# Edge slices of a graph attention kernel: without overlap, with a carry from slice to slice

## The edit

Slices of 1920 places follow each other without overlap, 105 of them. A node that reaches over a slice's end is finished in the later slice: the scan over the partitions begins with the carry of the slice before, ScalarE copies each accumulator into kept_acc in SBUF, TensorE takes the open node's row out of it (p_carry), VectorE scales that row, and TensorE adds it into the next accumulator. The packing has rows of two parts with 806 places (four with 404 before), with one more round of shifts, and the lists are stored one group of the table later. The loops end with six slices unrolled where they had three.

```diff
-HEAD = 40
-SUB = 4
-ROOM = 404
-SHIFT_BITS = 5
+SUB = 2
+ROOM = 806
+SHIFT_BITS = 6
...
-LIST_AT = 12
+LIST_AT = 13
...
-    NC = -(-M // (CAP - HEAD))
-    CE = -(-M // NC)
-    OV = CAP - CE
+    NC = -(-M // CAP)
...
+        p_carry = p_expand[0:1, 128:128 + D + HEADS]
...
+        pick = [sb(f"pick{q}", [P, 2]) for q in range(2)]
+        kept_acc = sb("kept_acc", [P, GW])
+        carry_row = sb("carry_row", [1, HW])
...
 # TensorE, agg_block
-                            pe.wait_ge(s["acc_read"], b - 1)
+                            pe.wait_ge(s["kept_ok"], b - 1)
                         pe.wait_ge(s["wide_ok"], b + 1)
                         for t in range(T):
...
+                            if t == 2 and not (isinstance(b, int) and b == 0):
+                                pe.wait_ge(s["kept_ok"], b)
+                                pe.matmul(p_carry, pick[1 - q][:, 1:2], kept_acc[:, 0:HW], start=True, stop=True).then_inc(s["brought"], 1)
+                            if t == T - 1 and not (isinstance(b, int) and b == 0):
+                                pe.wait_ge(s["carry_in"], b)
+                                pe.matmul(p_acc[q][:, 0:HW], ident[0:1, :], carry_row[:], start=False, stop=False)
...
 # ScalarE
+                    def pick_rows(b, q):
+                        return nc.scalar.copy(pick[q][:], chunk_base[:, 1:3, bass.ds(b, 1)].rearrange("p k n -> p (k n)"))
+
+                    def keep(b, q, s=s):
+                        act.wait_ge(s["main_done"], b + 1)
+                        if not (isinstance(b, int) and b == 0):
+                            act.wait_ge(s["acc_read"], b)
+                        pick_rows(b, q)
+                        nc.scalar.copy(kept_acc[:], p_acc[q][:, 0:GW]).then_inc(s["kept_ok"], 1)
...
+                        if not first:
+                            keep(b - 1, 1 - q)
...
 # VectorE, own_step and quotient
-                        acc = p_acc[q]
+                        acc = kept_acc
                         if i == 0:
-                            dve.wait_ge(s["main_done"], b + 1)
+                            dve.wait_ge(s["kept_ok"], b + 1)
...
 # VectorE, agg_block
+                        if later:
+                            c_before = ch.do(vec.tensor_copy(carF[:, 0:1], carF[:, P:P + 1]))
...
-                        vec.tensor_tensor_scan(carF[:, 1:P + 1], row_pen[:, 0, :], rows[:, 0, :], -BIG, ALU.add, ALU.max)
+                        if later:
+                            ch.after(c_before)
+                        vec.tensor_tensor_scan(carF[:, 1:P + 1], row_pen[:, 0, :], rows[:, 0, :], carF[:, 0:1], ALU.add, ALU.max)
...
+                            cb = ch.do(vec.tensor_tensor(brought, vF[0:1, :, 0], spread[0:1, 0, 0:HEADS], ALU.max))
...
+                            cb = ch.do(vec.tensor_tensor(brought, brought, spread[0:1, 0, HEADS:2 * HEADS], ALU.add))
...
+                            cb = ch.do(vec.scalar_tensor_tensor(brought, brought, SLOPE, brought, ALU.mult, ALU.max))
...
+                            vec.scalar_tensor_tensor(peak[0:1, T, :], runmax[0:1, 0, :], SLOPE, runmax[0:1, 0, :], ALU.mult, ALU.max)
...
+                            if i == 5 and later:
+                                dve.wait_ge(s["brought"], b)
+                                share = G_all[r][0:1, T, D:HW]
+                                vec.tensor_tensor(carry_row[:, 0:D].rearrange("p (h c) -> p h c", h=HEADS), p_carry[:, 0:D].rearrange("p (h c) -> p h c", h=HEADS), share.unsqueeze(2).to_broadcast([1, HEADS, C]), ALU.mult)
+                                vec.tensor_tensor(carry_row[:, D:HW], p_carry[:, D:HW], share, ALU.mult).then_inc(s["carry_in"], 1)
```

More of the change, by code:

```diff
@@ L132, in build @@
     NTURN = (TG + TURN - 1) // TURN
-    assert KT == 2 and NB * NBLK == N and NG * GRP == NB and NT * TB == NB and EC * ER == E and LP * SUB == EC and M >= CAP and NC * CE - M + 1 <= P and OV + 1 <= P and SUB * ROOM <= EC
+    assert KT == 2 and NB * NBLK == N and NG * GRP == NB and NT * TB == NB and EC * ER == E and LP * SUB == EC and NC * CAP - M + 1 <= P and SUB * ROOM <= EC
     def dram(name, shape, dt=F32):
         return nc.dram_tensor(name, shape, dt).ap()
-    dpad = dram("dpad", (NC * CE + OV + 2,))
-    spad = dram("spad", (NC * CE + OV,), I32)
+    dpad = dram("dpad", (NC * CAP + 2,))
+    spad = dram("spad", (NC * CAP,), I32)
     tables = [dram("table1", (NP, HWX)), dram("table2", (NP, HWX))]
@@ L170, in build @@
         block_base = sb("block_base", [P, NB])
-        chunk_base = sb("chunk_base", [P, 2, NC])
+        chunk_base = sb("chunk_base", [P, 3, NC])
         row_iota = sb("row_iota", [P, 1])
@@ L194, in build @@
         zero_i = sb("zero_i", [1, P], I32)
-        firsts = sb("firsts", [1, 2, NC])
+        firsts = sb("firsts", [1, NC])
         base_count = sb("base_count", [1, 2, NC])
@@ L213, in build @@
         pack_a, pack_b = (a[:].rearrange("p q j d -> p (q j d)")[:, 0:EC] for a in (xng_all, xg_all))
-        new_src, new_dst = dst_i[:, 0:SUB * ROOM], pack_a[:, 0:SUB * ROOM]
+        new_src, new_dst = dst_i[:, 0:SUB * ROOM], (pack_b, pack_a)[SHIFT_BITS % 2][:, 0:SUB * ROOM]
         stats_p = sb("stats", [P, TB, 6])
@@ L242, in build @@
         parts_rest = sb("parts_rest", [P, 2 * HEADS])
-        owned = [sb(f"owned{q}", [P, 1]) for q in range(2)]
+        pick = [sb(f"pick{q}", [P, 2]) for q in range(2)]
+        kept_acc = sb("kept_acc", [P, GW])
+        carry_row = sb("carry_row", [1, HW])
         node_iota_b = sb("node_iota_b", [P, P], BF16)
@@ L260, in build @@
         carB = sb("carB", [HEADS, P + 1])
-        runmax = sb("runmax", [P, T, HEADS])
-        alpha = sb("alpha", [P, T, HEADS])
-        logit = sb("logit", [P, T, HEADS])
+        runmax, peak = sb("runmax", [P, T, HEADS]), sb("peak", [P, T + 1, HEADS])
+        alpha = sb("alpha", [P, T + 1, HEADS])
+        logit = sb("logit", [P, T + 1, HEADS])
         self_s = sb("self_s", [P, 8, HEADS])
@@ L336, in build @@
         L = []
+        one_layer = (("sum_ok", "hh_done", "hh_copied"), ("norm_ok", "xres_ok", "stored2"))
         for l in range(2):
@@ L340, in build @@
                 "carry_ok", "back_done", "logit_ok", "exp_ok", "prod_ok", "main_done", "acc_read", "sarg_ok", "sexp_ok",
-                "feat_ok", "ft_done", "ft_copied", "hh_done", "hh_copied", "epi_done", "norm_ok")}
-            for n in ("src_ok", "dst_ok", "xres_ok", "stored", "stored2"):
+                "feat_ok", "ft_done", "ft_copied", "hh_done", "hh_copied", "epi_done", "norm_ok", "kept_ok", "brought", "carry_in") if n not in one_layer[1 - l]}
+            for n in (n for n in ("src_ok", "dst_ok", "xres_ok", "stored", "stored2") if n not in one_layer[1 - l]):
                 d[n] = [sem(f"{n}_l{l}_{q}") for q in range(2)]
@@ L423, in pad_lists @@
                     sp.wait_ge(s_zero, 4)
[L424 to L427, removed]
+                    sp.dma_start(dpad[0:1].rearrange("(a n) -> a n", a=1), sentinel[:, 0, 0:1]).then_inc(s_pad, 16)
+                    sp.dma_start(dpad[bass.ds(1 + M, NC * CAP + 1 - M)].rearrange("(a n) -> a n", a=1), sentinel[:, 1, 0:NC * CAP + 1 - M]).then_inc(s_pad, 16)
+                    sp.dma_start(spad[bass.ds(M, NC * CAP - M)].rearrange("(a n) -> a n", a=1), zero_i[:, 0:NC * CAP - M]).then_inc(s_pad, 16)
                 def zero_tails():
@@ L437, in store_lists @@
                     sp.wait_ge(s_list, 1)
-                    move_rows(sp, dpad[bass.ds(OV + 1, M)].rearrange("(p k) -> p k", p=ER), new_dst, s_pad)
-                    move_rows(sp, spad[bass.ds(OV, M)].rearrange("(p k) -> p k", p=ER), new_src, s_pad)
+                    move_rows(sp, dpad[bass.ds(1, M)].rearrange("(p k) -> p k", p=ER), new_dst, s_pad)
+                    move_rows(sp, spad[0:M].rearrange("(p k) -> p k", p=ER), new_src, s_pad)
                 def load_starts():
-                    sp.wait_ge(s_pad, 16 * 14)
-                    sp.dma_start(firsts[:, 0, :], bass.AP(dpad.tensor, dpad.offset + (OV + 1), [[M, 1], [CE, NC]])).then_inc(s_firsts, 16)
-                    sp.dma_start(firsts[:, 1, 1:NC], bass.AP(dpad.tensor, dpad.offset + CE, [[M, 1], [CE, NC - 1]])).then_inc(s_firsts, 16)
+                    sp.wait_ge(s_pad, 16 * 13)
+                    sp.dma_start(firsts[:], bass.AP(dpad.tensor, dpad.offset + 1, [[M, 1], [CAP, NC]])).then_inc(s_firsts, 16)
                 extra = {1: pad_lists, 3: zero_tails, LIST_AT: store_lists, LIST_AT + 1: load_starts}
@@ L462, in load_edges @@
                         sp.sem_inc(wait_here, 1)
-                        sp.dma_start(src_w[q][:], spad[bass.ds(b * CE, CAP)].rearrange("(p k) -> p k", p=P)).then_inc(s["src_ok"][q], 16)
-                        window = dpad[bass.ds(b * CE, CAP)]
+                        sp.dma_start(src_w[q][:], spad[bass.ds(b * CAP, CAP)].rearrange("(p k) -> p k", p=P)).then_inc(s["src_ok"][q], 16)
+                        window = dpad[bass.ds(b * CAP, CAP)]
```

(73 more changed lines are left out.)

## The computation

```python
def gat_conv(x, src, dst, W, att_src, att_dst, bias, n_nodes):     # H = 4 heads, 64 channels each
    h = (x @ W).reshape(n_nodes, Hh, Cc)
    a_src = (h * att_src).sum(-1)
    a_dst = (h * att_dst).sum(-1)
    alpha = leaky_relu(a_src[src] + a_dst[dst])
    m = jax.ops.segment_max(alpha, dst, num_segments=n_nodes)
    e = jnp.exp(alpha - m[dst])
    denom = jax.ops.segment_sum(e, dst, num_segments=n_nodes)
    w = e / jnp.clip(denom, 1e-16)[dst]
    out = jax.ops.segment_sum(w[:, :, None] * h[src], dst, num_segments=n_nodes)
    return out.reshape(n_nodes, Hh * Cc) + bias
...
x = x + gnn(layernorm(x))       # gat_conv, relu, gat_conv; a self loop is added to every node
x = x + ffn(layernorm(x))       # router over the mean, 2 of 8 experts, layer norm
```

## Baseline

| | |
|---|---|
| median of 3 runs | 4895.02 us (4891.23 to 4898.39) |
| the profiled execution: time, span | 4898.31 us, 4896.5 us |
| granted TensorE clock, mean | 0.807 |
| DVE (VectorE) busy | 3874.4 us, 79% |
| PE (TensorE) busy | 3787.3 us, 77% |
| POOL (GpSimd) busy | 3157.2 us, 64% |
| ACT (ScalarE) busy | 1736.2 us, 35% |
| chain that ended last | PE 24%, POOL 24%, issue 22%, DVE 20%, DMA 7%, ACT 3% |
| vF<-G, the first step of each slice on DVE | x216, 178.1 to 4270.2 us |

### Profiler output for the unedited kernel

One profiled execution on the slowest core, in us unless ns is written; L12 is line 12 of the kernel. 1 busy time (PEld: TensorE's weight loads), 2 busy tenths in 40 slices (PEclk: granted clock), 3 DMA queues, 4 the chain that ended last, 5 costly groups with the idle time before them and its releaser, 6 DMA issues.

```text
span 4896.5 us, 104082 instructions
## 1 busy us (share of the span) xinstructions
PE 3787.3 (77%) x26481; PEld 2962.9 (61%) x26481; DVE 3874.4 (79%) x18883; ACT 1736.2 (35%) x3654; POOL 3157.2 (64%) x3374
## 2 busy tenths in 40 slices
PE   8677777777777777775777777777777777779999
PEld 6455555555555555554555555555555555569998
DVE  7577777777777777776888888888888888967777
ACT  7433333333333333332333333333333333344444
POOL 5577777777777777766777777777777777600000
PEclk9788888888888888887777777777777777789999
DMA  7444444444444444444555555555555555434342
GB/s 212 126 125 123 125 122 125 122 124 123 125 122 125 124 123 124 123 110 113 142 146 142 146 141 147 142 147 141 147 142 141 146 140 146 124 90 100 84 100 72
DMA packets 400211, 629.74 MB, mean 129 GB/s; under 512 B 132992, under 2 KB 290163, under 8 KB 399855
## 3 DMA queue, kind: packets, MB, share of 16 engines
q0 software_dynamic: 155520, 438.15, 33.9%
q1 hardware_dynamic: 244351, 188.52, 14.2%
HBM read 541.28 MB, written 85.22 MB: 128 GB/s over the span
## 4 chain that ended last, share of the span: by engine, by line
PE 24%; POOL 24%; issue 22%; DVE 20%; DMA 7%; ACT 3%; DVEq 1%; SPq 0%; ACTq 0%; POOLq 0%
POOL G L654 24%; PE p_acc L814 8%; DMA G<-table,src_w 6%; PE p_acc L902 3%; PE p_st L898 3%; DVE G L1535 2%; ACT hs L1032 2%; DVE onehot_b L1334 2%; DVE x L1402 2%; PE p_rows L781 2%; PE p_h L902 1%; PE p_xt L902 1%; PE p_st L741 1%; DVE rs L1318 1%; PE p_rows L898 1%
## 5 line engine op out<-in xcount | busy, mean ns | idle before, releaser
L654 POOL DMA_INDIRECT G<-table,src_w x3240 | 3078.2, 950 | 1040.6 <-issue 942.2
L814 PE MATMUL p_acc<-G,onehot 128*128 128x265 f32 x6480 | 2083.7, 482 | 109.5 <-DVE G L1535 109.5
L814 PEld LDWEIGHTS p_acc<-G,onehot 128*128 128x128 f32 x6480 | 1517.5, 244 | 464.4 <-DVE G L1535 114.4
L1535 DVE TENSOR_TENSOR G<-G,p_h 128x512 f32<-128x512 f32 x1728 | 1049.9, 646 | 16.8 <-DVE x L1402 13.6
L1334 DVE TENSOR_SCALAR onehot_b<-node_iota_b,dloc 128x128 bf16<-128x128 bf16 x3240 | 726.9, 272 | 0.1
L741 PE MATMUL p_st<-ident_b,onehot_b 128*128 128x128 bf16 x3240 | 306.2, 247 | 407.1 <-DVE onehot_b L1334 407.0
L741 PEld LDWEIGHTS p_st<-ident_b,onehot_b 128*128 128x128 bf16 x3240 | 218.8, 110 | 518.3 <-DVE onehot_b L1334 259.6
L752 PE MATMUL p_expand<-parts_q,onehotT 128*128 128x8 bf16 x9720 | 327.7, 168 | 255.8 <-ACT onehotT L984 255.4
L984 ACT COPY onehotT<-p_st 128x1024 bf16<-128x1024 bf16 (+1 forms) x432 | 412.1, 954 | 313.4 <-PE p_st L741 304.3
L752 PEld LDWEIGHTS p_expand<-parts_q,onehotT 128*128 128x128 bf16 x9720 | 303.9, 104 | 278.1 <-ACT onehotT L984 274.9
L1008 ACT COPY hT<-p_xt 128x256 f32<-128x256 f32 x216 | 80.5, 373 | 1017.5 <-PE p_xt L765 1017.5
(11 more groups left out here) (288 smaller groups left out, 6434.2 us busy)
## 6 DMA issues: line engine op xcount, KB each, us to landing
G<-table,src_w POOLq DMA_INDIRECT x3240
hself<-table SPq DMA_DIRECT2D x216, 132.0 KB, 2.3
table<-hout SPq DMA_DIRECT2D x108, 132.0 KB, 1.8
x_d<-x SPq DMA_DIRECT2D x108, 128.0 KB, 2.5
xn_d<-xn SPq DMA_DIRECT2D x108, 128.0 KB, 2.9
xT_d<-hT SPq DMA_DIRECT2D x108, 128.0 KB
xres<-in_x SPq DMA_DIRECT2D x107, 128.0 KB, 2.5
G<-xT_d SPq DMA_DIRECT2D x25, 500.0 KB, 6.9
```

Of the source, the lines that this page charges most:

```text
L654: pool.indirect_dma_start(out=G[r][:, t, 0:HWX], out_offset=None, in_=tables[l], in_offset=bass.IndirectOffsetOnAxis(ap=src_w[q][:, t:t + ...
L814: m = pe.matmul(p_acc[q][:, 0:GW], onehot[q][:, t, :], G[r][:, t, :], start=(t == 0), stop=(t == T - 1))
L1535: vec.tensor_tensor(hv, hv, p_weight[:, t0:t1, :].unsqueeze(3).to_broadcast([P, t1 - t0, HEADS, C]), ALU.mult).then_inc(s["prod_ok"], 1)
```

## On the chip

New time over old: 1.0225, so slower.

The median of four runs went from 4896.7 to 5005.77 us, a ratio of 1.0225 (95% interval 1.0212 to 1.0237).

| | before | after | difference |
|---|---|---|---|
| before the first slice | 178.1 | 177.8 | -0.3 |
| layer one: first to last start (per slice) | 2010.9 (18.79) | 2026.7 (19.49) | +15.8 |
| between the layers | 53.3 | 60.0 | +6.7 |
| layer two: first to last start (per slice) | 2027.9 (18.95) | 2110.0 (20.29) | +82.1 |
| from the last start to the end | 626.3 | 628.7 | +2.4 |

The account below looks back on a forecast made before the run. GpSimd's gathers were taken to set the pace in both layers, with VectorE becoming the limit in the second after the change. A 112 us gain against 142 us of loss gave 30 us slower, about 4925 us (4865 to 4980).

Parts of the forecast that it names:

- The gain: Both layers: three slices fewer in each are 90 gathers, removing about 112 us where gathers stay the limit.
- That layer should win its 56 us: First layer: VectorE's waits per slice, 3.0 us for gathered rows and 0.75 us for p_acc, leave room; 56 us gained.
- VectorE becomes the limit: Second layer: 1.3 us of instructions, less 0.2 slack, plus 0.25 waiting: 1.35 us on each of 105 slices, 142 us lost.
- The added matmuls: TensorE's two matmuls delay ScalarE's copy, which VectorE's read awaits; waiting for the copy put at 0.25 us in layer two.

## Afterwards

### Why the prediction was wrong

The forecast was slower, 4925 us (4865 to 4980); it came out slower, at 5005.8, outside the range. The main cause of the loss: the carry's work was put in series into a loop that goes once per slice from TensorE's sums through VectorE and back, and that had about 1 us of room in the first layer. The new pieces in it are ScalarE's copy of the sums before VectorE may read them (0.6 us) and two matmuls among the sums (1.58 us in the chain, 1.1 us net there). Moving the copy behind VectorE's reads brought 5005.8 down to 4882.7 us, leaving out the two matmuls 4842 us, and leaving out everything that hands something on 4771 us.

- **The gain: right.** Three slices fewer in each layer were to bring 112 us at the gathers' pace. With slices without overlap but nothing handed on, the kernel took 4771 us, 120 us less than before.
- **"That layer should win its 56 us": the step that failed.** The first layer lost 16 us, a miss of 72. I took VectorE's waits (3.0 us per slice for gathered rows and 0.75 us for the sums) as room for anything added. They were room for work on VectorE, not for a delay of the sums. That VectorE waited 0.75 us for the sums in every slice said that this way was already tight. Its room stood on another engine: TensorE stopped amid the sums until VectorE had scanned the next slice's rows, 115 us in the layer or about 1 us per slice. The copy and the matmuls put 1.7 us in, the stops went to almost nothing, and 0.7 us per slice stuck out.
- **"VectorE becomes the limit" in the second layer: right sum by luck, wrong cause.** I counted 1.35 us per slice, and it was 1.34. But VectorE's seven new instructions, priced there at 1.3 us, changed 0.01 us when they were left out, while VectorE's busy time in that layer fell from 1802.5 to 1718.8 us. What cost was the copy (0.51 us came back with it behind the reads) and the matmuls (0.90 us without them), for which I had 0.25 us of waiting. Not waiting for gathers is no proof of being the limit: VectorE also waited for ScalarE and TensorE inside the loop.
- **The added matmuls** I named and gave no price of their own. They were the largest piece: without them the kernel took 164 us less.

The Trainium skill, in "Perfetto Trace Analysis", section "Identifying the Most-Contended Engine", takes VectorE's occupancy as a fair measure of how close it is to its roofline and advises to work on the engine with the highest occupancy first. In layer two VectorE was busy for 1802.5 of 2110.0 us, the most of all engines, and taking 84 us of work from it left the layer at 2109.0 us; here the measurement says otherwise, and the loop decides.

Why the copy can't simply run beside VectorE's reads: the Trainium skill's "PSUM — Partial Sum Buffer", section "PSUM bank collisions raise a hardware error", says that no two of TensorE, ScalarE and VectorE may access the same bank within the same partition at once, and that reads against reads collide too. No run here shows that; in the kernel with the copy moved, the copy comes behind the reads.

What stays open is how the rest in the second layer divides. With the copy moved it takes 19.78 us per slice against 18.85 with nothing handed on, most of it for the two matmuls; but they were taken out only together, not one by one, and no run had p_carry, the first of them, at another place among the sums. How much room that layer had isn't settled either: TensorE's stops amid the sums, until VectorE had scanned the next rows, fell there from 87.7 us (2300 to 4140 us, kernel before) to 50.2, and did not go to nothing. Why the sums' own records became shorter with the two matmuls among them, no run shows by itself.

### What to carry to other kernels

Before adding a step to a pipelined loop, follow the loop from one engine through the others back to itself, and count its room there; a wait for gathered rows on one engine is no room for a delay on the way through another. If a result has to be saved for later, let those who wait for it read first and save it after: moving the same copy behind the reads brought 123 us. And fewer turns at the pace-setting engine only pay as long as that engine still sets the pace: here the 120 us were lost to a loop that had been only about 1 us per slice below it.

### What the runs showed of the hardware

A small matmul was not a cheap one: p_carry, which takes the open node's row out of the copy, has one column of weights, and it took 0.95 us. That is nearly what a full one of the sums took just before it (1.07 us: two in 2.13), and more than one did later in the same slice (0.45 us: four, in eight records, in 1.79). The stretch decides. Windows over one slice of the changed kernel (us; the busy times of PE, PEld, DVE, ACT and POOL with their counts, then granted clock, DMA share, GB/s):

```profile
1031.73:1032.69 0.96, 0.96 (x4) 0.09 (x3) 0.88 (x2) 0.00 (x0) 0.77 (x1) 0.50 0.67 168
...
1038.43:1040.32 1.89, 1.89 (x11) 1.34 (x9) 1.69 (x8) 0.00 (x0) 1.29 (x2) 1.00 0.37 114
```

At the third tile, where p_carry stands, the granted clock was 0.50 (1.2 GHz), as it had been since the sums began at 1029.67; at the end of the same sums it was 1.00 (2.4 GHz). Before the sums began, TensorE had waited 1.27 us for VectorE's one-hots, 0.75 us for ScalarE's copies of them and 0.34 us for VectorE's product. So p_carry lies in the dear half of this slice, and its records took much the same in ten slices of layer one (590 to 638 ns); the add, in the other half at 1.00, took 0.63 us.
